# Second attention pass one tile later, one-hot batch at tile 3, earlier LayerNorm closings in a graph layer on one core

## The chip, the core and the metric

The kernel runs on one core of one Trainium2 chip. The metric is the device time of one execution in microseconds (us). TensorE (PE), VectorE (DVE), ScalarE (ACT), GpSimd (POOL) and SyncE (SP) each run a stream of their own, in order, and meet at semaphores.

## What is computed

The layer has 6250 nodes with 256 features, 100,000 edges of a graph convolution and 131,072 edges of a graph attention.

```python
xn = layernorm(x)
conv = relu(xn @ w0 + segment_sum((xn @ w1)[source], target))        # 100,000 edges
q, k = elu(xn @ Wq) + 1, elu(xn @ Wk) + 1                            # 8 heads of 32
attn = (q @ (k^T v per head)) / (q . sum(k)) @ Wproj + bproj         # linear attention
x2 = x + conv + attn
out = x2 + experts(layernorm(x2), gates from a graph attention)      # top 2 of 4 experts
```

## The kernel before

**Stages.** The nodes lie in NB = 49 blocks of 128. First (0 to 283 us) VectorE sorts the convolution's edges by target, as 128 x 1024 keys; its sort is a generator, `sort_keys` (L608), which gives control back after every step, and the loop at L653 counts the steps. The first 55 steps (0 to 54) exchange pairs within rows, two minima/maxima a step (L588, L589). After them TensorE turns the keys fourteen times (`turn_keys`, L1376, L1383), ScalarE moves halves back (`evict_half`, L1175) and VectorE goes on (`order_turned`, L591). Beside the sort, ScalarE makes the LayerNorm's statistics (`statistics`, L1188): 49 sums, then, once VectorE has given the mean (L656), 49 sums of squares; VectorE closes the variance (L659), ScalarE takes the root (L1202), VectorE the reciprocal and the bias (L662, L663). These three closings stand in the loop at steps 32, 48 and 50. Then come `block_a` on ScalarE and TensorE: normalise a block (L1208), transpose (L1365), project (L1370), evict, store. Fourteen blocks (EARLY_BLOCKS) stand ahead of the first turn on both engines, three ahead of each later one.

**Conv stage** (283 to 1463 us). The sorted edges make 832 tiles of 128, in GROUPS = 104 groups of G = 8. For each tile n, POOL gathers 128 rows of the messages with an indirect DMA (L531) into one of 16 buffers, once tile n - 16 is through TensorE (`conv_psum`); TensorE multiplies them by a one-hot matrix (`conv_tile`, L1425, L1431) into one of three banks, once VectorE has added tile n - 3; VectorE adds the result to the running sum (`conv_add`, L697, L703), after the addition of tile n - 1; ScalarE stores the sum to its block (`keep_run`, L1260, L1264). The one-hot matrices of a group are made in one VectorE instruction (`conv_onehots`, L691, L692), of 128 x 1024 elements from two SBUF inputs, into one of two buffers, one group ahead.

Beside the tiles each engine does other work at fixed tiles k of each group g, written by hand in four loops (VectorE L841, ScalarE L1268, TensorE L1509; SP loads x transposed, `load_xt`, each load two blocks after the projection that frees its buffer):

- one step of the sort of the second edge list on VectorE at k = 1, 4 and 7 until group 59;
- groups 0 to 48, first attention pass: key and value projections on TensorE (k = 1, 3), `exps_b` and `evict_v` on ScalarE (k = 3, 5), `elu` on VectorE (k = 6); `add_bias` (L718, L721; 1792 elements) at k = 3 of every seventh group;
- from group PASS2 = 51 on, second pass, for block u = g - 51: `project_q` (TensorE), `exps_b` (ScalarE), `elu` (VectorE, L711, L716), `attend` (TensorE, L1477), `normalisers` and `scale_heads` (VectorE, L737 to L742), `transpose_att` (TensorE), `evict_att` (ScalarE, L1258), `project_att` (TensorE), `add_attention` (VectorE, L754), spread over three groups;
- from group SEARCH_AT = 61 on, in a cycle of 6 tiles, a search in the second sorted list: `find_rows` (VectorE, tile 1 of the cycle, L789, L790), `select_rows` (TensorE, tiles 2 and 3, L1494, L1498), `count_rows` (VectorE, tiles 4 and 5, L798).

The waits that tie the second pass together are few: `project_q(u)` waits until `add_attention(u - 2)` has read the shared bank 4, and for `elu` of the block before; `attend(u)` waits for `elu(u)` and for `evict_att(u - 1)`; `transpose_att` for `scale_heads`; `project_att(u)` for `evict_att(u)` and for `elu(u + 1)`, which reads the same bank.

```python
def project_att(u):
    pe.wait_ge(att_ready, u + 1)
    if u + 1 < NB:
        pe.wait_ge(elu_ready, NB + u + 2)
    chunks(ps[:, 4, D:2 * D], cut(attT, P), cut(w_p, D)).then_inc(proj_psum, 1)
```

**Behind the conv stage** come scatters (from 1499 us), the graph attention's sums with the experts beside them (to about 2650 us), and the merge and the output. All wait for the last tile.

## Time and profile before

| | |
|---|---|
| median of 3 runs | 2860.32 us (2854.43 to 2862.56) |
| the profiled execution | 2852.98 us, span 2851.2 us |
| mean TensorE clock granted in it | 0.878 of full speed |
| PE / DVE / ACT / POOL busy | 72% / 74% / 30% / 64% of the span |
| instructions | 34308 |

Times in the trace are us from the span's start; in groups of instructions the mean of one is in ns. A bracket behind a row is the idle time of the engine just ahead of that instruction, and what ended it. L12 is line 12 of the kernel. "issue" is time in which an engine waited for nothing that the profile shows. Busy shares average over stages with different limits, so a stage is read by itself.

### The profile page before, as it was taken

What the parts mean: (1) busy time and instruction counts of PE and PEld (TensorE: products, weight loads), DVE (VectorE), ACT (ScalarE), POOL (GpSimd) and SP (SyncE); (2) the same over time, 40 slices, a digit from 0 to 9 for tenths busy, and PEclk for the clock granted to TensorE, in tenths of its full rate; (3) what the DMA queues carried; (4) which work ended last, traced back from release to release, by engine and by line L of the source; (5) the groups of instructions that cost most, each with busy time, mean ns of one, the idle gap of its engine ahead of it and who ended that gap; (6) DMA issues with size and microseconds to landing.
All of it is one profiled execution on the core that took longest, in us unless ns stands there. A gap on an engine that the chain in (4) does not pass through costs nothing.

```text
span 2851.2 us, 34308 instructions
## 1 busy us (share of the span) xinstructions
PE 2056.8 (72%) x9985; PEld 1568.2 (55%) x9985; DVE 2100.4 (74%) x4430; ACT 858.4 (30%) x2385; POOL 1813.2 (64%) x1799
## 2 busy tenths in 40 slices
PE   0774777877777676676659998999999999995400
PEld 0332444555544454454439887777777777774300
DVE  8588777777877777777774577777766777765679
ACT  4641333333333333333345232222222222221000
POOL 0000777777777776766637777777777777777510
PEclk9986788888887999999976999999999999997555
DMA  5331333333333333333351122222222221112136
GB/s 170 123 106 46 99 102 102 106 103 108 106 105 103 109 108 103 106 105 105 102 193 28 39 53 45 46 52 46 45 45 45 64 48 23 23 23 80 19 93 212
DMA packets 149592, 238.20 MB, mean 84 GB/s; under 512 B 44008, under 2 KB 109276, under 8 KB 149152
## 3 DMA queue, kind: packets, MB, share of 16 engines
q0 software_dynamic: 69728, 120.10, 17.9%
q1 hardware_dynamic: 79680, 115.90, 12.1%
q8 instruction: 84, 1.38, 0.2%
q14 instruction: 100, 0.82, 0.1%
HBM read 175.39 MB, written 60.45 MB: 83 GB/s over the span
## 4 chain that ended last, share of the span: by engine, by line
POOL 40%; DVE 20%; issue 17%; PE 14%; DMA 6%; ACT 3%; ACTq 1%; DVEq 0%; POOLq 0%
POOL work L531 37%; DMA work<-messages,work 6%; PE ps L1431 6%; PE ps L1370 5%; DVE work L703 4%; DVE x_sb L1165 3%; DVE acc L588 3%; DVE acc L589 2%; POOL first_target_terms L548 2%; ACT acc L1264 1%; PE ps L1498 1%; PE ps L1383 1%; ACT acc L1194 1%; DVE x_sb L754 1%; ACTq L1270 1%
## 5 line engine op out<-in xcount | busy, mean ns | idle before, releaser
L531 POOL DMA_INDIRECT work<-messages,work x832 | 885.8, 1065 | 566.9 <-DVE signal_word L689 276.2
L531 POOL DMA_INDIRECT work<-gat_rows,work x832 | 819.6, 985 | 253.5 <-issue 253.5
L1431 PE MATMUL ps<-work 128*128 128x256 f32 x1664 | 557.9, 440 | 158.6 <-DMA work<-messages,work 113.6
L1264 ACT ACTIVATE acc<-work 128x256 f32 x832 | 346.6, 417 | 792.1 <-DVE work L703 722.9
L703 DVE SCALAR_TENSOR_TENSOR work<-work,ps 128x256 f32<-128x256 f32 x831 | 396.6, 477 | 250.8 <-PE ps L1431 226.1
L1431 PEld LDWEIGHTS ps<-work 128*128 128x128 f32 x1664 | 310.3, 211 | 316.6 <-DMA work<-messages,work 211.1
L1370 PEld LDWEIGHTS ps<-acc,work 128*128 128x128 f32 x3136 | 399.5, 200 | 55.0 <-issue 7.9
L1328 ACT ACTIVATE work<-ps,b_col 128x128 f32<-128x128 f32 x784 | 224.1, 369 | 656.7 <-PE ps L1370 656.5
L1370 PE MATMUL ps<-acc,work 128*128 128x128 f32 x3136 | 399.0, 283 | 0.0
L1576 PE MATMUL ps<-work 128*128 128x256 f32 x1568 | 371.7, 380 | 0.8 <-ACT work L1328 0.8
L1601 PE MATMUL ps<-hrow,work 128*128 128x400 f32 (+1 forms) x768 | 302.5, 514 | 79.5 <-DVE work L1004 79.5
L1370 PE MATMUL ps<-work 128*128 128x256 f32 (+1 forms) x980 | 229.1, 367 | 145.7 <-DVE x_sb L754 76.9
L1576 PEld LDWEIGHTS ps<-work 128*128 128x128 f32 x1568 | 284.2, 191 | 31.6 <-ACT work L1328 1.0
L1370 PEld LDWEIGHTS ps<-work 128*128 128x128 f32 x980 | 171.2, 207 | 203.0 <-issue 94.5
L1004 DVE TENSOR_TENSOR work<-ps,work 128x400 f32<-128x400 f32 (+1 forms) x384 | 209.8, 562 | 18.9 <-PE ps L1601 10.3
L1601 PEld LDWEIGHTS ps<-hrow,work 128*128 128x128 f32 x768 | 140.1, 194 | 145.0 <-DVE work L1004 87.8
L1012 DVE TENSOR_REDUCE work<-work 128x16 f32<-128x784 f32 x192 | 186.2, 970 | 6.6
L922 DVE TENSOR_TENSOR work<-ps,work 128x256 f32<-128x256 f32 x148 | 62.5, 422 | 124.3 <-PE ps L1576 121.0
L953 DVE TENSOR_TENSOR work<-work 128x256 f32<-128x256 f32 x16 | 12.6, 789 | 161.5 <-DMA work<-gat_rows,work 161.4
L692 DVE TENSOR_TENSOR work<-iota_h,work 128x1024 f32<-128x1024 f16 x104 | 127.4, 1225 | 0.0
L1370 PE MATMUL ps<-acc 128*128 128x512 f32 x196 | 103.0, 653 | 0.0
L977 DVE TENSOR_TENSOR_SCAN work<-work 128x64 f32<-128x64 f32 x320 | 94.7, 368 | 2.1
(282 smaller groups left out, 2285.4 us busy)
## 6 DMA issues: line engine op xcount, KB each, us to landing
experts_out<-work SPq DMA_DIRECT2D x37, 512.0 KB, 2.7
work<-experts_out SPq DMA_DIRECT2D x37, 512.0 KB, 4.9
work<-messages,work POOLq DMA_INDIRECT x832, 2.8
work<-gat_rows,work POOLq DMA_INDIRECT x832
work<-x_n_t SPq DMA_DIRECT2D x98, 128.0 KB, 2.2
running_sums<-work SPq DMA_DIRECT2D x16, 768.0 KB, 4.6
x_n_t<-acc SPq DMA_DIRECT2D x49, 128.0 KB, 1.8
messages<-acc SPq DMA_DIRECT2D x49, 128.0 KB, 1.7
```

The lines of the kernel that those rows point to most:

```text
L531: gp.indirect_dma_start(out=dest, out_offset=None, in_=table, in_offset=bass.IndirectOffsetOnAxis(ap=column, axis=0)).then_inc(arrived, 16)
L692: V.tensor_tensor(oh[g % 2].rearrange("p (a b) -> p a b", b=P), iota_h[:].rearrange("p (a b) -> p a b", a=1).broadcast_to((P, G, P)), dlo[ ...
L703: V.scalar_tensor_tensor(run[n % R_RING], run[(n - 1) % R_RING], same[:, n:n + 1], ps[:, 5 + n % BANKS, 0:D], ALU.mult, ALU.add).then_inc( ...
L977: st.did(V.tensor_tensor_scan(o[:, f], f4[:, h], x, o_old[:, f, CW - 1:CW] if c else 0.0, ALU.mult, ALU.add))
L1004: ins = V.tensor_tensor(picked3[:, :, a:b], ps[:, 4 + (2 * n + h) % 3, 0:(b - a) * HW].rearrange("p (t r) -> p r t", r=HW), hi_mask[:, i * ...
L1012: do(V.tensor_reduce(R[c % R_BUFS][:, at:at + HW], picked3, AX.X, ALU.add))
L1264: A(acc[:, bass.ds(at, D)], run[n % R_RING], ACT.Copy).then_inc(conv_kept, 1)
L1328: ins = A(hT[n % 2][:, c * P:(c + 1) * P], ps[:, n % 2, c * P:(c + 1) * P], ACT.Gelu, bias=b1_col[:, e * FC + c:e * FC + c + 1])
L1370: ins = M(out, left[c], right[c], start=(c == 0), stop=(c == C - 1))
L1431: M(ps[:, 5 + n % BANKS, 0:D], oh[n // G % 2][:, n % G * P:(n % G + 1) * P], rows[n % ROWS_RING], start=True, stop=True).then_inc(conv_psu ...
L1576: ins = M(ps[:, 2 + n % 2, 0:D], hT[n % 2][:, f * P:(f + 1) * P], w2[:, (e * FC + f) * D:(e * FC + f + 1) * D], start=(f == 0), stop=(f == ...
L1601: M(ps[:, 4 + (2 * n + h) % 3, 0:(b - a) * HW], made_oh[n // 2 % 2][:, n % 2 * P:(n % 2 + 1) * P], hrow3[:, a:b, 0:HW], start=True, stop=T ...
```

## The change

Three parts. The LayerNorm's closings go from steps 32, 48 and 50 to steps 15, 36 and 38. The one-hot batch of the next group goes from tile 0 to tile 3. In the second attention pass `project_q` goes from tile 1 to 2, `exps_b` from 3 to 4, `elu` from 5 to 6, `attend` from tile 7 to tile 0 of the next group, `normalisers` and `scale_heads` from 1 to 2, `transpose_att` from 3 to 4, `project_att` from 6 to 7; `evict_att` (5) and `add_attention` (0) stay. No instruction is added or removed.

```diff
@@ VectorE, sort of the convolution's edges
             for step, _ in enumerate(sort_keys(c_srt)):
-                if step == 32:
+                if step == 15:
                     dve.wait_ge(a_stats, NB)
                     V.tensor_scalar(nmean[:], sums[:], -1 / D, None, ALU.mult).then_inc(mean_ready, 1)
-                if step == 48:
+                if step == 36:
                     dve.wait_ge(a_stats, 2 * NB)
                     V.tensor_scalar(ssq[:], ssq[:], 1 / D, EPS, ALU.mult, ALU.add).then_inc(var_ready, 1)
-                if step == 50:
+                if step == 38:
                     dve.wait_ge(std_ready, 1)
...
@@ VectorE, conv stage
                     conv_add(n)
-                    if k == 0 and g + 1 < GROUPS:
+                    if k == 3 and g + 1 < GROUPS:
                         conv_onehots(g + 1)
...
                     if k == 0 and 0 <= u - 2 < NB:
                         add_attention(u - 2)
-                    if k == 1 and 0 <= u - 1 < NB:
+                    if k == 2 and 0 <= u - 1 < NB:
                         normalisers(u - 1)
                         scale_heads(u - 1)
-                    if k == 5 and 0 <= u < NB:
+                    if k == 6 and 0 <= u < NB:
                         elu(NB + u)
@@ ScalarE
-                    if k == 3 and 0 <= u < NB:
+                    if k == 4 and 0 <= u < NB:
                         exps_b(NB + u)
                     if k == 5 and 0 <= u - 1 < NB:
                         evict_att(u - 1)
@@ TensorE
                     u = g - PASS2
-                    if k == 1 and 0 <= u < NB:
+                    if k == 0 and 0 <= u - 1 < NB:
+                        attend(u - 1)
+                    if k == 2 and 0 <= u < NB:
                         project_q(u)
-                    if k == 3 and 0 <= u - 1 < NB:
+                    if k == 4 and 0 <= u - 1 < NB:
                         transpose_att(u - 1)
-                    if k == 6 and 0 <= u - 1 < NB:
+                    if k == 7 and 0 <= u - 1 < NB:
                         project_att(u - 1)
-                    if k == 7 and 0 <= u < NB:
-                        attend(u)
```

## Rows read from the trace of the kernel before

**Rows 1.** Page, chain that ended last, shares of the span by engine.

```profile
POOL 40%; DVE 20%; issue 17%; PE 14%; DMA 6%; ACT 3%; ACTq 1%; DVEq 0%; POOLq 0%
```

**Rows 2.** Timeline, 31 to 117 us: start, duration, engine, line, operation, [idle before].

```profile
31.03 0.19 ACT L1194 ACTIVATION_READ_ACCUMULATOR acc<-x_sb 128x1 f32 x1
...
57.01 0.18 DVE L656 TENSOR_SCALAR nmean<-sums 128x49 f32<-128x49 f32 x1
57.22 0.51 ACT L1194 ACTIVATE acc<-x_sb,nmean 128x256 f32<-128x256 f32 x1 [26.01 <-DVE nmean L656]
...
81.45 0.19 DVE L659 TENSOR_SCALAR ssq<-ssq 128x49 f32<-128x49 f32 x1 [3.10 <-ACT acc L1194]
82.73 0.25 ACT L1202 ACTIVATE std<-ssq 128x49 f32<-128x49 f32 x1
84.82 1.09 ACT L1208 ACTIVATE acc<-x_sb,nbias,rstd 128x256 f32<-128x256 f32 x2 [1.84 <-DVE nbias L663]
...
115.30 0.87 PE ps L1383 x8
116.70 0.69 DVE L605 TENSOR_TENSOR acc<-ps,acc 128x512 f32<-128x512 f32 x1 [25.81 <-ACT acc L1180]
```

**Rows 3.** Groups on POOL, 283 to 844, then 976 to 1459 us: busy, mean ns.

```profile
L531 POOL DMA_INDIRECT work<-messages,work x392 | 442.0, 1128 | 395.3 <-DVE signal_word L689 276.2 <-issue 81.0 <-PE ps L1431 38.1
L531 POOL DMA_INDIRECT work<-messages,work x344 | 341.6, 993 | 142.4 <-PE ps L1431 87.1 <-issue 55.2
```

**Rows 4.** Timeline of POOL and DVE, 360 to 363 and 409 us.

```profile
360.47 1.22 DVE L692 TENSOR_TENSOR work<-iota_h,work 128x1024 f32<-128x1024 f16 x1
360.69 1.82 POOL L531 DMA_INDIRECT work<-messages,work  x1 [0.30 <-issue]
362.82 1.29 POOL L531 DMA_INDIRECT work<-messages,work  x1 [0.30 <-issue]
...
409.40 2.65 POOL L531 DMA_INDIRECT work<-messages,work  x1 [0.30 <-issue]
```

**Rows 5.** Stretch 976 to 1459 us: busy (instructions) by engine, PEclk, DMA share, GB/s.

```profile
976.00:1459.00 483.00, 332.92 (x1673) 237.57 (x1673) 374.54 (x1000) 164.78 (x424) 340.88 (x344) 0.99 0.37 104
```

**Rows 6.** Timeline of DVE: the batches for groups 62 and 99.

```profile
994.37 1.28 DVE L692 TENSOR_TENSOR work<-iota_h,work 128x1024 f32<-128x1024 f16 x1
...
1414.88 1.22 DVE L692 TENSOR_TENSOR work<-iota_h,work 128x1024 f32<-128x1024 f16 x1
```

**Rows 7.** Timeline, 1199 to 1211 us, from one batch to the next.

```profile
1199.07 1.28 DVE L692 TENSOR_TENSOR work<-iota_h,work 128x1024 f32<-128x1024 f16 x1
1200.27 0.41 DVE L754 TENSOR_TENSOR x_sb<-x_sb,ps 128x256 f32<-128x256 f32 x1
1200.60 0.47 DVE L703 SCALAR_TENSOR_TENSOR work<-work,ps 128x256 f32<-128x256 f32 x1
1200.83 1.13 PE L1370 MATMUL ps<-work 128*128 128x128 f32 x8 [1.94 <-DVE x_sb L754]
1200.99 0.15 DVE L737 TENSOR_SCALAR work<-ps 128x8 f32<-128x8 f32 x1
1201.95 0.28 DVE L789 TENSOR_SCALAR work<-iota_f,firstb 128x128 f16<-128x128 f32 x1
1202.53 0.47 DVE L703 SCALAR_TENSOR_TENSOR work<-work,ps 128x256 f32<-128x256 f32 x1
...
1206.32 0.28 DVE L711 TENSOR_SCALAR work<-work 128x256 f32<-128x256 f32 x1
1206.98 0.74 DVE L798 TENSOR_SCALAR_CACHE_REDUCE work<-ps,tcol 128x512 f16<-128x512 f32 x1
1207.26 1.13 PE L1370 MATMUL ps<-work 128*128 128x256 f32 x4 [1.58 <-ACT work L1258]
...
1208.22 0.59 PE L1431 MATMUL ps<-work 128*128 128x256 f32 x2
...
1210.23 1.22 DVE L692 TENSOR_TENSOR work<-iota_h,work 128x1024 f32<-128x1024 f16 x1
```

## The prediction

> **What bounds the kernel now.** I read the chain that ended last, the start of the timeline, the gather groups, and one group of the second attention pass. The chain gives most of its time to POOL's gathers at L531 [rows 1]. Two parts of it are touched by the change.
>
> The first is the LayerNorm. ACT finishes the 49 sums at 31.22 us (31.03 + 0.19), but VectorE issues the mean only at 57.01, after step 32 of the sort; ACT idles 26.01 us and starts the squares at 57.22. The variance follows at 81.45, with VectorE now waiting 3.10 us, and normalisation starts at 84.82 [rows 2]. The fourteen early blocks then run back to back on TensorE until the first turn of the keys at 115.30, for whose result VectorE stands idle 25.81 us [rows 2]. After that the sort and its turns run in series until the gathers may start.
>
> The second is the conv stage. A gather that nothing holds takes 0.945 us plus 0.30 us to the next, so eight tiles take 9.97 us. In groups 0 to 48 there is no other gap: 392 gathers average 1.128 us, 0.183 above 0.945, and the 0.30 us pauses are all the idle time there is behind the start (81.0 + 38.1 = 119.1 us, 392 x 0.30 = 117.6) [rows 3]. So POOL sets this part, at 11.4 us a group. The excess is 392 x 0.183 = 71.7 us. Its source shows in rows of both engines [rows 4]: a gather that starts 0.22 us after a one-hot batch takes 1.82 us, one in a sort step 1.29, one in a bias addition 2.65. Each lasts 0.945 us beyond about the end of the VectorE instruction.
>
> The Trainium skill (SBUF — State Buffer, Who interferes with whom) states that a VectorE instruction with two SBUF inputs contends with a GpSimd instruction that reads SBUF, and infers that tensor_tensor leaves descriptor generation alone. This case's trace agrees with the first (0.88 us of stretch [rows 4]); by the second the batch could be put anywhere for nothing, the first pass's term below would be 0, and these 71.7 us would not exist.
>
> From 976 to 1459 POOL waits: 142.4 us idle less 344 x 0.30 = 103.2 leaves 39.2 us, beside 344 x 0.048 = 16.5 us of stretch [rows 3]. VectorE is busy 78% and TensorE 69% of it [rows 5], so neither is full; they wait for each other. Batches 62 and 99 are 420.5 us and 37 groups apart, 11.37 us a group [rows 6].
>
> **LayerNorm closings.** They remove no instruction. One step is 1.326 us (the mean is issued 33 steps and 43.7 us after the first pair). Step 15 closes 17 steps before step 32: 57.01 - 22.55 = 34.46 us, 3.2 us after the last sum, so VectorE waits for nothing. Squares start at 34.67 and take their 24.2 us (57.22 to 81.43): 58.87. Step 36 closes at 57.01 + 4 x 1.326 + 0.11 = 62.43, 3.5 us later, so no wait either; the standard deviation is there 1.53 us later (82.98 - 81.45), before step 38 needs it at +2.6. Normalisation starts 3.37 us after the variance, at 65.80 instead of 84.82: **-19.0 us** [rows 2]. The early blocks end at 96.3 instead of 115.3; VectorE, freed of its 3.10 us, reaches the turn at about 87.8 and still waits, some 7 us instead of 25.81. So all 19.0 pass to the turn and to the first gather. The cover is 3.2 and 3.5 us: a later x would cost one for one. The stores of the blocks go to a queue that is empty then.
>
> **One-hot batch at tile 3, first pass.** The batch (1.22 us) is the same; what can change is which gather starts inside it. The addition for a tile starts about 4.3 us after its gather, so an operation behind the addition meets the gather four later at 0.21 us [rows 4]. Ahead of the batch now stand the sort steps of tiles 4 and 7; ahead of it then those of tiles 7 and 1. Each stretches a gather between by up to 0.35 and moves the next back. A gather's place in an operation is 0.21, plus what the gathers between were stretched, less what VectorE is late; it is held to the end of the half of the sort step (0.56 and 1.20) or of the batch (1.09). Stepping round the group: tile 1, place 0.21, held 0.35; batch, place 0.21 + 0.35 = 0.56, held 0.53; tile 4, VectorE late by 0.33 behind the batch, place 0.21 + 0.35 + 0.53 - 0.33 = 0.76, held 0.44; tile 7, place 0.21 + 0.53 + 0.44 = 1.18, held none; and tile 1 again at 0.21. Together 1.32 us a group. Now it is (71.7 - 7 x 1.70) / 49 = 1.22. That costs 49 x 0.1 = 5 us. The bias addition, every seventh group, follows the batch directly: the gather held by the batch leaves, the next starts 1.25 us later inside the bias and is held about 0.65 instead of 1.70: -7 us. Together **-2 us**. The bounds: each batch held 0.2 more or less and sort steps as much together, 49 x 0.3 = 15 us either way; I keep -15 to +12.
>
> **Second pass.** Costs from start to start [rows 7]: addition 0.40, batch 1.20, attention add 0.33, normalise and scale 0.96, find 0.58, elu 0.66, count 0.67; the tile's result is there 0.63 us after it starts on TensorE, a tile takes 0.44 of its queue. TensorE's query projection at tile 1 waits 1.94 us for the attention add, which stands behind the batch, and the output projection at tile 6 waits 1.58 us for evict_att and elu; then come tile 7 (0.96 later) and tile 0 [rows 7]. Laying these costs in the order of the old code over the three group forms (the search repeats every 6 tiles, so every 3 groups) gives 11.17, 11.6 and 11.46 us; the trace has 11.16 for the first (1199.07 to 1210.23) [rows 7] and 3 x 11.37 = 34.1 for three [rows 6], so the costs hold.
>
> The same for the new order, from the addition of tile 0. Form A: attention add 0.40; addition 1 at 0.88 (TensorE has attend first), find, addition 2 at 1.86, normalise, additions and batch to 4.80, addition 4, count, addition 5, count, addition 6, elu ends 8.07; output projection 8.13 to 9.09; tile 0 after it, 9.72. The query projection, at tile 2 from 1.12 us, no longer waits. Form B: counts at tiles 2 and 3 and find at 5; elu ends 9.26, projection to 10.29, a selection 0.43, tile 0: 11.35. Form C: addition 5 waits for a tile behind a selection until 7.26; elu ends 9.26; VectorE and TensorE both reach 10.93. Sum 32.0 for three, 10.67 a group, against POOL's floor of 9.97 plus the batch's stretch: 0.43 if gathers fall evenly over it, 0.88 if each falls where it does in [rows 4], so 10.4 to 10.85. I take 10.8.
>
> In groups 51 to 60 the sort goes on. The same count gives 10.5 us, under POOL's 11.15 (9.97 and 1.2 of stretch), so POOL is at group 61 at 977.5 instead of 976 [rows 5]. Now VectorE falls behind in these groups until all 16 buffers are full, which holds POOL from then on; in the new order it doesn't, and the end is POOL's: 977.5 + 39 x 10.8 + 4 x 10.6 = 1441.1, so the last gather starts 1.25 us sooner, at 1439.9. It starts just ahead of 1459 now [rows 5]: **-18.9 us**. With 10.5 a group it is -31, with 11.2 it is -4. The transfers of x are issued one group ahead, as before, and attention on each queue is moved as a whole; behind the later output projection stands tile 0, which is in the count. TensorE's clock, 0.99 here [rows 5], is the uncertain cover.
>
> **Sum.** 19.0 + 2 + 18.9 = 40 us. The profiled execution is 2852.98 (span 2851.2), 7.3 below the median 2860.32; the difference carries over: 2860.3 - 40 = **2820 us**.
>
> **Rivals.** (B) The stall only moves: project_att at tile 7 leaves tile 0 alone behind it, and the group stays near 11.3. For it: form B is 11.35 in my own count. Against: A and C aren't. Then 19 + 2 + 3 (what groups 51 to 60 give): about 2836. (C) Gathers mostly miss the batch and the first pass gains: 19 + 12 + 25 = 56, 2804. (D) Gathers lock to the batch: held 0.88 each, up from 0.5, in the first pass (+19) and POOL at 10.9 after it (-15): about 2845. (E) Slower: the same lock where every sort step, too, catches its gather at the start of its first half (0.5 instead of about 0.25, three a group, 147 in all: +37); with +19 from the batch and nothing won in the second pass, -19 + 56 = +37, 2897. It decides where the first pass loses more than the closings' 19 us: from 0.39 us more a group over 49 groups on (1.85 instead of 1.46). Against: of the groups now, the stretch averages half of that case. (F) The closings don't bring normalisation forward: only if the sums end after 34.46, which they don't.
>
> **Chances.** The forecast as a whole 0.50 (2808 to 2834), B 0.17, C 0.17, D 0.12, E 0.02, F and others 0.02. The range 2803 to 2843 takes in B and C. A measurement of this kernel can tell 0.3%, 8.6 us: faster by more 0.95, within 0.03, slower 0.02.
>
> **What would show it.** Normalisation (L1208) at 65.8 and the first gather at 264.2, else the first step is wrong. Gathers of the first pass at 1.128 us on average, within 0.03. The query projection without its wait in the second pass; batches about 10.8 us apart; POOL's waits there down from 39 to under 20 us, and stretch up. If TensorE's clock there falls to 0.9, its part of each form grows and B comes true.

## The result, and the profile after

The change makes the kernel faster: 2823.34 us (median of 4 runs, 2814.5 to 2827.59) against 2857.38 us for the kernel before in the same comparison (4 runs, 2852.48 to 2862.56); the ratio is 0.9877, with a 95% interval of 0.9846 to 0.9908. The prediction was 2820 us, 2803 to 2843. The total is within 4 us of it, but of the three terms of its sum only one came as said: one was some eight times too small, and of the third hardly anything came.

| | after |
|---|---|
| the profiled execution | 2814.5 us, span 2812.8 us |
| mean TensorE clock granted in it | 0.869 of full speed |

The profiled execution is the fastest of the four. The others stand at 2823 to 2828, so the trace accounts for 38.4 us of span (2851.2 - 2812.8) where the medians differ by 34.

The chain that ended last in the kernel after, by engine, beside [rows 1]:

```profile
POOL 38%; DVE 20%; issue 16%; PE 16%; DMA 7%; ACT 2%; ACTq 1%; DVEq 0%; POOLq 0%
```

POOL gives up two points and TensorE takes two; no other share moves by more than one. The timeline of the start, as in [rows 2]:

```profile
34.43 0.18 DVE L656 TENSOR_SCALAR nmean<-sums 128x49 f32<-128x49 f32 x1
34.65 0.51 ACT L1194 ACTIVATE acc<-x_sb,nmean 128x256 f32<-128x256 f32 x1 [3.48 <-DVE nmean L656]
...
62.35 0.18 DVE L659 TENSOR_SCALAR ssq<-ssq 128x49 f32<-128x49 f32 x1
...
65.74 1.09 ACT L1208 ACTIVATE acc<-x_sb,nbias,rstd 128x256 f32<-128x256 f32 x2 [2.93 <-DVE nbias L663]
...
95.61 1.04 PE L1383 MATMUL ps<-ident,acc 128*128 128x128 f32 x8
...
97.17 0.69 DVE L605 TENSOR_TENSOR acc<-ps,acc 128x512 f32<-128x512 f32 x1 [9.40 <-ACT acc L1180]
```

VectorE waits for no statistics any more. Normalisation is at 65.74 instead of 84.82, the turn on TensorE at 95.61 instead of 115.30, and of VectorE's 25.81 us ahead of its result 9.40 are left. POOL's groups, beside [rows 3], for groups 0 to 48, 49 to 60 and 61 to 103 (busy, mean ns | idle before, and what ended it):

```profile
L531 POOL DMA_INDIRECT work<-messages,work x392 | 426.1, 1087 | 374.6 <-DVE signal_word L689 255.5 <-issue 75.3 <-PE ps L1431 43.9
...
L531 POOL DMA_INDIRECT work<-messages,work x96 | 103.4, 1077 | 29.2 <-issue 15.8 <-PE ps L1431 13.4
...
L531 POOL DMA_INDIRECT work<-messages,work x344 | 347.3, 1010 | 134.6 <-PE ps L1431 67.9 <-issue 66.7
```

How to read them against [rows 3]. The first gather waits 255.5 us for L689 instead of 276.2: **-20.7 us**. The first pass takes 426.1 + 75.3 + 43.9 = 545.3 us instead of 442.0 + 119.1 = 561.1: **-15.8 us**, all of it in the mean of a gather (1.087 instead of 1.128). From group 61 on it is 347.3 + 134.6 = 481.9 instead of 341.6 + 142.4 = 484.0: **-2.1 us**. Groups 49 to 60 (1.2 us more) and what lies behind the last gather (1.0 us less) make up the rest.

In that last stretch idle time beyond the 0.30 us a gather fell from 39.2 to 31.4 us, and stretch rose from 16.5 to 344 x (1.010 - 0.945) = 22.4. One group form shows why so little came of it. First TensorE, VectorE and POOL in the timeline of the kernel after:

```profile
1206.32 0.60 PE L1431 MATMUL ps<-work 128*128 128x256 f32 x2
...
1210.50 0.19 PE L1494 MATMUL ps<-pcol,work 128*128 128x1 f16 x1 [2.64 <-DVE work L790]
1210.55 1.01 PE L1498 MATMUL ps<-work 128*128 128x512 f16 x2
...
1211.35 1.06 PE L1431 MATMUL ps<-work 128*128 128x256 f32 x2
...
1212.21 1.91 PE L1370 MATMUL ps<-work 128*128 128x256 f32 x4
...
1215.87 0.48 DVE L703 SCALAR_TENSOR_TENSOR work<-work,ps 128x256 f32<-128x256 f32 x1 [2.93 <-PE ps L1431]
1216.10 0.94 POOL L531 DMA_INDIRECT work<-messages,work  x1 [2.10 <-PE ps L1431]
```

and the same time by stretches (columns as in [rows 5]):

```profile
1192.61:1202.34 9.73, 7.26 (x41) 5.64 (x40) 8.71 (x27) 3.88 (x10) 7.34 (x8) 1.00 0.38 108
1202.34:1210.50 8.16, 5.25 (x32) 3.74 (x30) 6.98 (x19) 2.81 (x8) 6.38 (x6) 0.95 0.42 115
1210.50:1216.20 5.70, 5.70 (x16) 4.07 (x17) 1.77 (x5) 1.00 (x3) 2.94 (x4) 0.50 0.33 93
1216.50:1220.00 3.50, 2.96 (x19) 2.41 (x18) 3.40 (x12) 1.25 (x3) 2.56 (x4) 1.00 0.36 107
```

The first line is form A from one tile 0 to the next, at the full clock. In form B TensorE has waited 2.64 us for `find_rows`; from 1210.50 the granted clock is 0.50 (1.2 GHz) for 5.7 us. TensorE is busy all of that time: a tile's pair takes 1.06 us instead of 0.60, the output projection 1.91. VectorE stands 2.93 us for it, then POOL 2.10 us. The whole stretch from group 61 on, beside [rows 5]:

```profile
940.60:1422.40 481.80, 358.57 (x1664) 262.60 (x1662) 371.69 (x996) 163.30 (x424) 347.31 (x344) 0.89 0.37 105
```

TensorE is busy some 25 us longer than in [rows 5] (358.57 against 332.92, for nearly the same number of instructions) because its clock is 0.89 instead of 0.99, while VectorE is busy a little less (371.69 against 374.54).

### The profile page after: what moved, and what is told of

The parts are those of the page before. It is cut to its first block, busy times and chain, and to the rows that moved or that the text cites. A ratio compares the mean times of both kernels' runs of the same rounds, so it can differ in the third digit from the quotient of the medians.

```text
span 2812.8 us, 34308 instructions
## 1 busy us (share of the span) xinstructions
PE 2065.9 (73%) x9985; PEld 1584.4 (56%) x9985; DVE 2099.7 (75%) x4430; ACT 855.5 (30%) x2385; POOL 1803.9 (64%) x1799
## 4 chain that ended last, share of the span: by engine, by line
POOL 38%; DVE 20%; issue 16%; PE 16%; DMA 7%; ACT 2%; ACTq 1%; DVEq 0%; POOLq 0%
POOL work L531 36%; DMA work<-messages,work 7%; PE ps L1431 7%; PE ps L1370 5%; DVE work L703 4%; DVE x_sb L1165 3%; DVE acc L588 3%; DVE acc L589 2%; POOL first_target_terms L548 2%; PE ps L1498 2%; ACT acc L1264 1%; DVE work L798 1%; PE ps L1383 1%; ACTq L1270 1%; PE ps L1452 1%
## 5 line engine op out<-in xcount | busy, mean ns | idle before, releaser
L531 POOL DMA_INDIRECT work<-messages,work x832 | 876.9, 1054 | 538.5 <-DVE signal_word L689 255.5
L1431 PEld LDWEIGHTS ps<-work 128*128 128x128 f32 x1664 | 311.5, 212 | 352.3 <-DMA work<-messages,work 215.8
L1576 PEld LDWEIGHTS ps<-work 128*128 128x128 f32 x1568 | 284.5, 192 | 31.4 <-ACT work L1328 0.6
L1370 PE MATMUL ps<-work 128*128 128x256 f32 (+1 forms) x980 | 237.5, 378 | 53.2 <-DVE work L716 52.4
L1370 PEld LDWEIGHTS ps<-work 128*128 128x128 f32 x980 | 184.7, 216 | 94.5 <-issue 44.6
```

The source lines that it names most:

```text
L531: gp.indirect_dma_start(out=dest, out_offset=None, in_=table, in_offset=bass.IndirectOffsetOnAxis(ap=column, axis=0)).then_inc(arrived, 16)
L1370: ins = M(out, left[c], right[c], start=(c == 0), stop=(c == C - 1))
L1431: M(ps[:, 5 + n % BANKS, 0:D], oh[n // G % 2][:, n % G * P:(n % G + 1) * P], rows[n % ROWS_RING], start=True, stop=True).then_inc(conv_psu ...
L1576: ins = M(ps[:, 2 + n % 2, 0:D], hT[n % 2][:, f * P:(f + 1) * P], w2[:, (e * FC + f) * D:(e * FC + f + 1) * D], start=(f == 0), stop=(f == ...
```

## The experiments

All medians are of 4 or 5 runs, against the kernel before on the same chip (its own median was 2856.73 us beside runs 1 to 4, 2857.87 beside runs 5 to 8, 2857.41 beside runs 9 to 11 and 2862.28 beside run 12). To compare them, the table has three numbers out of the one trace that each kernel has, worked out as in the last section: the stretch of the 392 gathers of groups 0 to 48, that is 392 x (mean - 0.945 us); and for the 344 gathers of groups 61 to 103, POOL's time (busy and idle) and the clock granted to TensorE. POOL's floor there is 344 x 1.245 = 428.3 us.

| kernel | median us | ratio, 95% interval | stretch to group 48 | POOL's time from group 61 | granted clock there |
|---|---|---|---|---|---|
| before | | | 71.7 | 484.0 | 0.99 |
| after | 2823.34 | 0.9877 [0.9846, 0.9908] | 55.7 | 481.9 | 0.89 |
| 1, closings alone | 2839.11 | 0.9939 [0.9926, 0.9953] | 70.6 | 486.7 | 0.98 |
| 2, batch alone | 2884.63 | 1.0096 [1.0081, 1.0111] | 57.2 | 525.0 | 0.86 |
| 3, attention alone | 2841.88 | 0.9951 [0.9937, 0.9964] | 71.7 | 471.7 | 0.91 |
| 4, one wait filled | 2821.44 | 0.9871 [0.9856, 0.9886] | 58.8 | 477.2 | 0.92 |
| 5, find earlier | 2816.52 | 0.9859 [0.9844, 0.9874] | 55.3 | 478.3 | 0.88 |
| 6, batch back from group 51 | 2814.36 | 0.9846 [0.9833, 0.9860] | 59.6 | 473.0 | 0.91 |
| 7, as 6, find earlier | 2783.65 | 0.9746 [0.9732, 0.9759] | 61.9 | 443.8 | 0.98 |
| 8, three waits filled | 2795.89 | 0.9783 [0.9765, 0.9801] | 60.8 | 456.2 | 0.98 |
| 9, as 7, one-hots by tile to group 50 | 2760.45 | 0.9655 [0.9640, 0.9671] | 39.6 | 445.0 | 0.97 |
| 10, as 9, in all groups | 2787.43 | 0.9749 [0.9725, 0.9773] | 35.7 | 483.2 | 0.90 |
| 11, as 6, one matmul more | 2792.09 | 0.9766 [0.9750, 0.9781] | 64.3 | 449.8 | 0.97 |
| 12, as 7, batch at tile 2 | 2793.52 | 0.9765 [0.9746, 0.9785] | 63.5 | 445.0 | 0.98 |

### One part at a time

**Run 1**, the closings of the change and nothing else.

```diff
-                if step == 32:
+                if step == 15:
...
-                if step == 48:
+                if step == 36:
...
-                if step == 50:
+                if step == 38:
```

> The kernel before with the closings at steps 15, 36 and 38 alone. My theory: normalisation starts at 65.8 us and the first gather at about 262.5 instead of 283.2, and nothing else moves: 20 us (19 to 21) below the kernel before, ratio 0.993; gathers of groups 0 to 48 stretched by 72 us in all as before, search stage 34.1 us per three groups. Rival (part of the gain of the first pass comes with the earlier start, through another phase of the gathers): first pass at 11.1 us a group and 30 us or more below before.

Measured 2839.11, 17.6 us less, a little short of the 19 to 21 expected. The theory holds in kind: normalisation is at 65.69, the first gather waits 259.3 us for L689 instead of 276.2 (16.9 less) and starts at 266.29 and not at 262.5, and the first pass keeps its stretch (70.6).

**Run 2**, the batch alone.

```diff
-                    if k == 0 and g + 1 < GROUPS:
+                    if k == 3 and g + 1 < GROUPS:
                         conv_onehots(g + 1)
```

> The kernel before with the one-hot batch at tile 3 alone. My theory: the whole gain of the first pass (16 us in the changed kernel) is the batch's: groups 0 to 48 at 11.1 us instead of 11.46, sum of the stretch 56 us instead of 72. In the second pass the query projection's wait for the attention add goes from 1.94 to under 0.9 us, so groups of the search stage take 10.5 to 11.0 us and the kernel gains 16 + 5 to 25 us. Rival (the second pass stays at 34.1 us for three groups whatever is moved): 16 us below before, ratio 0.994.

Measured 2884.63, 27.9 us more, where both the theory and its rival had a gain. The theory was right on the first pass: it gains 14.5 us, nearly as in the kernel after, so that gain is the batch's own. It was wrong behind it: from group 61 on POOL takes 41 us more. Groups of TensorE in that stretch:

```profile
L1370 PE MATMUL ps<-work 128*128 128x256 f32 x168 | 63.4, 513 | 74.9 <-ACT work L1258 74.9
...
L1494 PE MATMUL ps<-pcol,work 128*128 128x1 f16 x49 | 8.8, 180 | 35.2 <-DVE work L790 35.2
```

In the kernel before, the same groups have 55.9 us of idle time and a mean of 412 ns, and 23.7 us. One of the waits, and the clock granted ahead of it and behind:

```profile
1185.68 2.07 PE L1370 MATMUL ps<-work 128*128 128x256 f32 x4 [2.91 <-ACT work L1258]
```

```profile
1165.50:1185.68 20.18, 13.73 (x75) 10.00 (x73) 17.21 (x48) 7.41 (x20) 14.47 (x17) 0.98 0.37 111
1185.68:1191.50 5.82, 5.82 (x17) 4.21 (x18) 1.22 (x3) 0.83 (x2) 1.85 (x2) 0.50 0.20 53
```

In the old order the batch at tile 3 stands on VectorE shortly ahead of what the output projection at tile 6 needs, the eviction `evict_att` at tile 5 and `elu`. In every third group the projection now waits some 2.9 us, for `evict_att` (L1258), and the clock is at 0.50 behind the wait shown. By which path the batch delays that eviction was not followed.

**Run 3**, the attention alone, on all three engines (the last hunks of the change; of VectorE's and TensorE's these).

```diff
-                    if k == 5 and 0 <= u < NB:
+                    if k == 6 and 0 <= u < NB:
                         elu(NB + u)
...
-                    if k == 6 and 0 <= u - 1 < NB:
+                    if k == 7 and 0 <= u - 1 < NB:
                         project_att(u - 1)
```

> The kernel before with the second attention pass moved by one tile alone. My theory: first gather and first pass as before (283.2; 11.46 us a group). With the batch still at tile 0 the query projection at tile 2 has its attention add at 2.0 us, so it waits little; form B (find at tile 5, select at tile 6) leaves TensorE waiting over 2.5 us and its granted clock falls to 0.5 behind that, 13 us or more for that group, three groups at 34 us: the same time as before within 3 us. Rival (no clock involved, the moved projections are just as serial): also the same time, but the clock stays at 1.0 through the group. If the moves alone gain over 5 us, both are wrong.

Measured 2841.88, 15 us less; POOL takes 471.7 us instead of 484.0 from group 61 on. Both expectations missed: there is a gain, though less than the 18.9 us that the prediction gave the second pass. The clock is 0.91 here, against 0.99 in the kernel before, but it falls elsewhere than expected: not in form B, but behind the output projection's wait for `elu`, of 1.94 to 2.07 us, in 11 of 13 cases.

The three alone sum to -17.6 + 27.9 - 15.0 = -4.7 us; together they give -34. The part that isn't a sum is the batch's: in the search stage it costs 41 us beside the old order of the attention (525.0 - 484.0) and 10 beside the new (481.9 - 471.7).

### Is it the clock?

**Run 4**, the kernel after with matmuls of no use ahead of the selection of form B, which waited 2.64 us.

```diff
+FILL = 5
...
                         if at == 2 and b < NB:
+                            if k == 6:
+                                for _ in range(FILL):
+                                    M(ps[:, 2, BANK // 2:BANK], ident[:], w_q[:, 0:D], start=True, stop=True)
                             select_rows(b, 0)
```

> The changed kernel with five matmuls (about 2.2 us at full clock) into an unused half bank ahead of the selection at tile 6, one group in three: work added, none removed. Clock theory: TensorE no longer idles 2.64 us there, the clock stays at 1.0, form B takes 11.4 us instead of 13.5, three groups 32.0 to 32.5 instead of 34.16, and the kernel is 12 to 18 us faster than the changed one (about 2808, ratio to before 0.982 to 0.984). Rival (the order alone makes form B 13.5 us long): the same time or up to 5 us slower, form B still over 13 us.

Measured 2821.44: nothing won beyond the spread of its runs (2817.13 to 2822.93). In form B the long wait and the fall of the clock are gone, but in form A, where TensorE waits 2.12 us for `elu`, the clock now falls after 6 of 13 waits; in the kernel after it does so after one of 13. One of the six (over the 4 us from this row on the clock was 0.60):

```profile
1206.84 2.04 PE L1371 MATMUL ps<-work 128*128 128x256 f32 x4 [2.12 <-DVE work L717]
```

**Run 8**, the same with all three long waits filled: 4 such matmuls ahead of the selection of form B, 3 in the form with the selection at tile 4, 3 ahead of the output projection in form A.

```diff
+FILL = {6: 4, 4: 3}
...
                     if k == 7 and 0 <= u - 1 < NB:
+                        if g >= SEARCH_AT and (g - SEARCH_AT) % 3 == 0:
+                            for _ in range(3):
+                                M(ps[:, 2, BANK // 2:BANK], ident[:], w_q[:, 0:D], start=True, stop=True)
                         project_att(u - 1)
...
                         if at == 2 and b < NB:
+                            if k in FILL:
+                                for _ in range(FILL[k]):
+                                    M(ps[:, 2, BANK // 2:BANK], ident[:], w_q[:, 0:D], start=True, stop=True)
                             select_rows(b, 0)
```

> The kernel after with matmuls of no use ahead of TensorE's three long waits of the search stage (4 ahead of the one that held 2.64 us, 3 in the form with the selection at tile 4, 3 ahead of the output projection where it waited 2.12 us). They take no result away and only fill waits. Theory: the falls of the granted clock make the stage slow, so with all three filled the clock is at 1.00 all through, three groups take 32 to 32.8 us instead of 34.1, and the time falls by 13 to 25 us, to about 2803. Rival: the order of the work alone sets 34 us (VectorE's chain), whatever the clock: then the clock stands at 1.00 and the time stays within 4 us of 2822.

Measured 2795.89, 27 us less than the kernel after, with 10 matmuls more in every three groups. The stretch from group 61 on, by engine and by POOL's group:

```profile
950.80:1406.90 456.10, 378.28 (x1904) 285.04 (x1904) 372.16 (x990) 164.75 (x427) 351.42 (x344) 0.98 0.39 111
```

```profile
L532 POOL DMA_INDIRECT work<-messages,work x344 | 351.4, 1022 | 104.8 <-issue 77.7 <-PE ps L1432 27.1
```

POOL's idle time is 104.8 us where 103.2 is the least: it waits for nobody, and 344 x (1.022 - 0.945) = 26.5 us of stretch are what is left above its floor. The rival, that the order of the work sets 34 us for three groups whatever the clock, is out: three groups take 3 x 456.2 / 43 = 31.8 us.

### Where the batch should stand

**Run 6**, the kernel after with the batch at tile 0 again from group 51 on.

```diff
-                    if k == 3 and g + 1 < GROUPS:
+                    if k == (3 if g < PASS2 else 0) and g + 1 < GROUPS:
```

> The kernel after, with the one-hot batch at tile 3 in groups 0 to 50 alone and at tile 0, as before the change, from group 51 on. Theory: the batch at tile 3 wins about 15 us in the first pass and loses in the search stage what the attention moves would win there, so the parts now add: first gather 20 us earlier, 15 us less stretch up to group 48, 10.8 us a group in groups 51 to 60 and 11.0 in groups 61 to 98 as with the attention moves alone. Together 47 us less than the kernel before, about 2810, 12 us less than the kernel after. Rival: the loss in the search stage comes from where the gathers stand when it begins (set by the first pass), not from the batch's place in it: then the stage stays at 11.2 us a group and the time at 2822.

Measured 2814.36, some 9 us less than the kernel after (ratios 0.9846 and 0.9877, whose intervals overlap). The stage is run 3's (473.0 us against 471.7) and not the kernel's after (481.9), so by these traces the batch's place decides there, not what the first pass left. The parts add up to 43.5 us where 47 were expected: the first pass won 12 us here and not 15.

**Run 11**, run 6 with one matmul of no use in every third group.

```diff
                     if k == 7 and 0 <= u - 1 < NB:
+                        if g >= SEARCH_AT and (g - SEARCH_AT) % 3 == 0:
+                            M(ps[:, 2, BANK // 2:BANK], ident[:], w_q[:, 0:D], start=True, stop=True)
                         project_att(u - 1)
```

> The kernel with the batch at tile 0 from group 51 on (2814.36 us), plus one matmul of no use ahead of the output projection in every third group, where TensorE waits 1.94 to 2.07 us and its granted clock then mostly falls to 0.50. Nothing else changes. Theory: the wait shrinks to 1.6 us, the clock stays at 1.00, and the stage goes from 11.03 to 10.4 us a group: 2790, 20 to 27 us less for one matmul more in three groups. Rival: find's place, not the clock, made the gain of the run with find one tile earlier: then the time stays within 5 us of 2814.

Measured 2792.09, 22 us less for work that nobody needs, and close to the theory's 2790. Run 6, then run 11, from group 61 on:

```profile
947.10:1420.00 472.90, 360.16 (x1663) 261.37 (x1663) 372.66 (x996) 162.56 (x422) 337.96 (x344) 0.91 0.38 107
```

```profile
948.90:1398.50 449.60, 342.50 (x1688) 246.16 (x1687) 370.58 (x996) 163.90 (x425) 344.96 (x344) 0.97 0.39 112
```

TensorE runs 25 instructions more and is busy 17.7 us less. The rival is out too: `find_rows` stands where it stood. What the filled wait gives back is the clock, 0.97 instead of 0.91.

**Run 5**, the kernel after with `find_rows` at tile 0 of the search's cycle.

```diff
-                        if at == 1 and b < NB:
+                        if at == 0 and b < NB:
                             find_rows(b)
```

> The kernel after with the rows' search (find) one tile earlier: in the group form where TensorE waits 2.64 us for it and the granted clock then falls to 0.50, the wait ends 0.5 to 0.9 us sooner. Theory: the clock stays at 1.00 in that form, which then takes 11.4 us instead of 13.5; if no other form takes the fall over, the stage goes from 34.1 to about 32 us for three groups and the time falls by 20 to 27 us, to about 2798. Rival (as the filled wait showed): the fall turns up behind TensorE's next longest wait, of about 2.1 us for elu in another form, and the time stays within 5 us of 2822.

Measured 2816.52: between the two, nearer the rival's 2822 than the theory's 2798. In form B the wait is 2.02 us instead of 2.64 and the clock still falls (0.57 to 0.64 over the 4 us behind it). It now falls after all 13 of the 2.12 us waits for `elu` too.

**Run 7**, run 6 with that same edit.

```diff
-                    if k == 3 and g + 1 < GROUPS:
+                    if k == (3 if g < PASS2 else 0) and g + 1 < GROUPS:
...
-                        if at == 1 and b < NB:
+                        if at == 0 and b < NB:
```

> As the run before it (batch at tile 3 up to group 50, at tile 0 behind), with the rows' search (find) one tile earlier. Theory: TensorE's waits for find end up to 0.9 us sooner, fewer of them are followed by a lower granted clock, and the stage goes from 11.0 to about 10.8 us a group: 6 to 8 us less than that run. Rival: find, moved ahead of an addition, holds up that addition, which TensorE waits for, so the wait only moves: within 3 us of it, with as many stretches at a granted clock of 0.50.

Measured 2783.65, 31 us less than run 6, four times what the theory said. POOL's group from group 61 on:

```profile
L531 POOL DMA_INDIRECT work<-messages,work x344 | 339.0, 985 | 104.8 <-issue 61.5 <-PE ps L1431 43.3
```

With both edits POOL waits for nobody (104.8 again) at a clock of 0.98. A group takes 443.8 / 43 = 10.32 us, of which 9.97 are POOL's floor. I had priced the removed stalls alone and not that with them the stage passes to another bound. TensorE's wait for `elu` in every third group is 1.94 to 2.03 us here, against 1.94 to 2.07 in run 6, but the clock falls after 2 of 13, against 11 of 13. Why so few here isn't shown.

### What stretches the gathers

**Run 9**, run 7 with the one-hots of groups 1 to 51 made tile by tile, from one SBUF input and a column of scalars.

```diff
+            dlo_f = tgt[:, 0:CONV_NT]
+            do(V.tensor_copy(dlo_f, dlo))
...
+            def conv_onehot(n):
+                at = n % G * P
+                ins = V.tensor_scalar(oh[n // G % 2][:, at:at + P], iota_h[:], dlo_f[:, n:n + 1], None, ALU.is_equal)
+                if n % G == G - 1:
+                    ins.then_inc(conv_oh, 1)
...
-                    if k == (3 if g < PASS2 else 0) and g + 1 < GROUPS:
+                    if g < PASS2:
+                        conv_onehot(n + G)
+                    if k == 0 and PASS2 <= g < GROUPS - 1:
                         conv_onehots(g + 1)
```

> As the run with batch at tile 0 from group 51 on and find one tile earlier (2783.65 us), but in groups 0 to 50 the one-hots of the next group are made tile by tile, eight operations of 128 columns with one SBUF input beside a column of scalars, in place of one batch with two SBUF inputs. Theory: the batch stretches the gathers only because it reads two SBUF inputs; then its 23.4 us of stretch in the first pass go, and some of the 6.1 us in the bias additions behind it, and the first pass has 33 to 40 us of stretch instead of 62.3: 2750 to 2762 us. Rival: any long read or write of SBUF by VectorE stretches them: then the same or more stretch, and eight operations of 0.2 to 0.3 us hold VectorE up besides: 2780 to 2800.

Measured 2760.45, 23 us less than run 7 and the fastest of all, 97.0 us under the kernel before. POOL's group to group 48, then VectorE's one-hots in that stretch:

```profile
L531 POOL DMA_INDIRECT work<-messages,work x392 | 409.9, 1046 | 378.0 <-DVE signal_word L689 258.8 <-issue 83.2 <-PE ps L1441 36.0
```

```profile
L699 DVE TENSOR_SCALAR work<-iota_h,work 128x128 f32<-128x128 f16 x386 | 115.6, 299 | 0.0
```

VectorE works longer on them (8 x 0.299 = 2.39 us a group instead of 1.22) and the kernel is faster, as POOL bounds this part. Stretch falls from 61.9 to 39.6 us. Each gather's stretch can be put down to the VectorE instruction that runs 0.2 us after the gather's start: in run 7 the batch has 23.6 us of it, the sort steps (L588, L589) 27.9 and the bias additions 6.1; in run 9 the new operations have none, and the other two, with two SBUF inputs each, still have 25.1 and 8.7.

**Run 10**, the same in all groups, with the column of scalars in float16 as it lies there, where run 9 had made a float32 copy of it.

```diff
-            dlo_f = tgt[:, 0:CONV_NT]
-            do(V.tensor_copy(dlo_f, dlo))
...
-                ins = V.tensor_scalar(oh[n // G % 2][:, at:at + P], iota_h[:], dlo_f[:, n:n + 1], None, ALU.is_equal)
+                ins = V.tensor_scalar(oh[n // G % 2][:, at:at + P], iota_h[:], dlo[:, n:n + 1], None, ALU.is_equal)
...
-                    if g < PASS2:
+                    if g + 1 < GROUPS:
                         conv_onehot(n + G)
-                    if k == 0 and PASS2 <= g < GROUPS - 1:
-                        conv_onehots(g + 1)
```

> As the run before it, with the one-hots tile by tile in all groups (the scalars in float16). Theory: the search stage's 13 us of stretch go as well, 10.33 to 10.0 us a group: 10 to 13 us less than that run. Rival: in the search stage VectorE is busy 85% of a group of 10.33 us, and eight operations of 0.28 us instead of one of 1.13 add 1.1 us to a group; VectorE is then late, TensorE's waits grow past 2.02 us, its granted clock falls, and a group takes 11 us or more: 25 us or more above that run.

Measured 2787.43, 27 us more than run 9: the rival's case, with its price. The scalars' type is not what costs: up to group 48 one operation takes 302 ns on average here and 299 in run 9. From group 61 on the stretch is nearly nothing, and POOL waits all the same:

```profile
L531 POOL DMA_INDIRECT work<-messages,work x344 | 327.9, 953 | 155.5 <-PE ps L1438 96.7 <-issue 58.8
```

VectorE is busy 25 us more there than in run 9, TensorE waits 2.71 us for `elu` in every third group, and its clock is 0.90. The same edit wins 23 us where POOL is the bound and loses 27 where VectorE had little time to spare (it was busy 371 of 445 us in run 9).

**Run 12**, run 7 with the batch at tile 2 in groups 0 to 50.

```diff
-                    if k == (3 if g < PASS2 else 0) and g + 1 < GROUPS:
+                    if k == (2 if g < PASS2 else 0) and g + 1 < GROUPS:
```

> As the run of 2783.65 us (batch at tile 3 up to group 50, at tile 0 behind, find one tile earlier), with the batch at tile 2 in groups 0 to 50. Seven kernels with the batch at tile 3 there have 56 to 65 us of stretch up to group 48, three with it at tile 0 have 71 to 72. Theory: at tile 0 the batch stands between the sort steps of tiles 7 and 1, so VectorE is late for one or the other and its operations meet the gathers again at the worst place; at tile 2 or 3 it has a step close by on one side only, so tile 2 gives 56 to 65 us too, and the time is 2778 to 2790. Rival: only what follows the batch counts (at tile 0 a sort step follows one tile behind, at tile 3 too, at tile 2 two behind), or the place is chance: then the stretch lies outside 54 to 67 us, at 70 or more, and the time at 2793 or more.

The stretch, 63.5 us, is in the theory's band, the time of 2793.52 in the rival's; by the ratios, 0.9765 [0.9746, 0.9785] and 0.9746 [0.9732, 0.9759], it can't be told from run 7. Tile 0 is the worst of the three places, but that a sort step on both sides makes it so isn't shown.

## Why the prediction was right in its total, and where it was wrong

**Closings: right.** 19.0 us forecast, 20.7 in the profile, 17.6 by the medians of run 1. Normalisation was forecast at 65.80 and is at 65.74, the first gather at 264.2 and is at 262.5; in the ten other kernels with the early closings it is at 264.1 to 266.3, so 1.6 to 3.8 of the 20.7 us may be this one execution's. The remaining wait ahead of the turn is 9.40 us and not "some 7"; the prediction's own numbers give 25.81 + 3.10 - 19.0 = 9.9.

**Batch in the first pass: the term was mis-sized.** 2 us forecast, 15.8 measured in the kernel after; the eight kernels with the batch at tile 3 there (the kernel after, runs 2, 4 to 8 and 11) have 55.3 to 64.3 us of stretch against 70.6 to 71.7 in the three with it at tile 0. So 6 to 16 us, from code that is the same in this part: most within the bound of 15 us, the kernel after just past it. The sign named for it, a gather of 1.128 us on average within 0.03, failed with 1.087. The step that failed is "stepping round the group": it takes one place per operation as the place of every group. It had the bias addition fall to 0.65 us; by the gathers that start under it, it fell from 1.57 to 1.01. It held the batch's gather for 0.53 us; that is 0.35 in the kernel after and 0.52 before. It held the gathers of the sort steps for 0.35 + 0.44 = 0.79 us a group; by the instruction that runs 0.2 us after a gather's start that is 27.5 / 49 = 0.56 in the kernel after and 30.5 / 49 = 0.62 before. In [rows 4] the gather that meets the batch starts 0.22 us after it, and of the first 50 batches 16 have theirs between 0.20 and 0.25, but the rest lie anywhere from -0.07 to 1.12. In the kernel after they lie anywhere from -0.10 to 1.15, with one cluster at 0.85, where little is held. Why the cluster moved there is open; run 12 was meant to tell and did not.

**Second pass: the term failed, and rival B came true.** 18.9 us forecast, 2.1 measured. The walk was right where the clock was: form A was forecast at 9.72 us and took 9.73, form C at 10.93 and took 10.90 (1181.71 to 1192.61). Form B was forecast at 11.35 and took 13.53 (1202.34 to 1215.87). Three groups took 34.16 us (the sum of the three) instead of 32.0, and 34.1 before. The step that failed is that the costs of [rows 7], taken at a clock of 1.00, were used for an order in which the clock is 0.89. The text had the condition right ("If TensorE's clock there falls to 0.9, its part of each form grows and B comes true"; it is 0.89), but it did not follow TensorE's idle time through its own three forms. The query projection did lose its wait, as forecast, but the selection's wait grew. Three groups of TensorE over the stage, in the kernel before, then after:

```profile
L1370 PE MATMUL ps<-work 128*128 128x128 f32 x320 | 45.2, 284 | 61.3 <-DVE x_sb L754 61.3
L1370 PE MATMUL ps<-work 128*128 128x256 f32 x168 | 48.6, 412 | 55.9 <-ACT work L1258 55.9
L1494 PE MATMUL ps<-pcol,work 128*128 128x1 f16 x49 | 8.6, 175 | 23.7 <-DVE work L790 23.7
```

```profile
L1370 PE MATMUL ps<-work 128*128 128x128 f32 x320 | 42.2, 275 | 0.0
L1370 PE MATMUL ps<-work 128*128 128x256 f32 x164 | 56.4, 477 | 45.1 <-DVE work L716 44.3 <-ACT work L1258 0.7
L1494 PE MATMUL ps<-pcol,work 128*128 128x1 f16 x49 | 8.7, 178 | 52.2 <-DVE work L790 52.2
```

In form A the output projection now waits 2.12 us, for `elu`. In form B the selection stands at tile 6, where the output projection no longer stands ahead of it, and it waits 2.64 us. In the kernel before the longest wait that comes back in every third group is 1.94 us, and after none of the 12 did the clock fall.

Runs 4, 8 and 11 show the mechanism: useless matmuls in the waits give 22 to 27 us where all long repeated waits are filled, and nothing clear of the spread where one is left. With the clock at 0.98 the kernel after's own order takes 456.2 / 43 = 10.6 us a group (run 8). The forecast of 10.8 at the full clock was thus fair, and the bound then is POOL, as it said: the batch's stretch was put at 0.43 to 0.88 us a group, and all stretch is 26.5 / 43 = 0.62. Of the signs named for this term, the query projection's wait went; POOL's waits fell from 39.2 to 31.4 us and not under 20, and groups 61 to 99 are 11.20 us apart and not 10.8.

**Groups 51 to 60: right.** 11.15 us a group forecast from POOL; POOL's 80 gathers of these groups take 11.13 us a group, and 11.01 before.

**The total** was near by luck, because two errors cancelled: 14 us too little in one term, 17 too much in the other. The kernel after is rival B's second pass with rival C's first pass, each of them given 0.17, and the terms measured, 20.7 + 15.8 + 2.1 = 38.6 us, are what the profile shows.

**What stretches a gather.** The one-hot batch stretches a gather while it reads two SBUF inputs; made with one input and a column of scalars, it no longer does. In run 9 the 57 gathers up to group 48 that have one of the new operations running 0.2 us after their start average 0.948 us, and none takes over 0.951. The new operations are also shorter, 0.28 us instead of 1.22; one of that length with two inputs was not run, but a gather held to the end of such an operation would take over 1.14 us. The Trainium skill (SBUF — State Buffer, Who interferes with whom) states that a VectorE instruction with two SBUF inputs contends with a GpSimd instruction that reads SBUF. Run 9 agrees, with 22 us less stretch.

## What to carry to other kernels

Before an order by hand is judged by busy time, follow TensorE's own waits through every form of it: here a wait of 2.64 us had 5.7 us at half the clock behind it, which made the group some 2 us longer, and in another order one useless matmul in a wait of some 2 us won 22 us. A stage that two in-order engines share is priced with the clock that its waits leave, and then by the next bound (here POOL's floor of 9.97 us a group), since in run 7 taking the last stalls away was worth four times what the stalls alone were priced at. Where POOL issues indirect DMAs back to back, VectorE's instructions with two SBUF inputs are paid for in POOL's time; give them one input and scalars, but only where VectorE has the time.

## What was not expected of the hardware

- **The granted clock has no simple edge in the length of a wait.** These are the waits of TensorE that come back in every third group from group 61 on, and after how many the clock was under 0.70 over the next 4 us; after all others it was 1.00.

| kernel | wait, us | falls |
|---|---|---|
| before | 1.94 | 0 of 12 |
| run 6 | 1.94 to 2.07 | 11 of 13 |
| run 7 | 1.94 to 2.03 | 2 of 13 |
| after | 2.12 | 1 of 13 |
| run 4 | 2.12 | 6 of 13 |
| run 5 | 2.12 | 13 of 13 |
| run 5 | 2.02 | 12 of 12 |
| after | 2.64 to 2.88 | 11 of 12 |
| run 10 | 2.71 | 10 of 13 |

One wait each in the kernel before and in run 6, and the 4 us behind it:

```profile
1098.48 1.13 PE L1370 MATMUL ps<-work 128*128 128x128 f32 x8 [1.94 <-DVE x_sb L754]
1098.48:1102.48 4.00, 3.71 (x22) 2.87 (x23) 2.52 (x9) 1.70 (x5) 2.21 (x3) 1.00 0.38 109
```

```profile
1104.96 1.88 PE L1370 MATMUL ps<-work 128*128 128x256 f32 x4 [1.94 <-DVE work L716]
1104.96:1108.96 4.00, 4.00 (x14) 3.22 (x15) 2.02 (x5) 0.46 (x2) 3.09 (x4) 0.57 0.35 100
```

What decides between them stays open.
- **The hold works in both directions.** In run 9 an operation with one SBUF input that starts within a gather can itself be long: here 0.42 us instead of 0.28, starting 0.57 us after the gather.

```profile
501.65 0.95 POOL L531 DMA_INDIRECT work<-messages,work  x1 [0.30 <-issue]
...
502.22 0.42 DVE L699 TENSOR_SCALAR work<-iota_h,work 128x128 f32<-128x128 f16 x1
```

It ends 0.99 us after the gather began. Of the 408 operations 45 are long, from 0.36 to 0.52 us, and all 45 start within a gather; 40 of those gathers take 0.94 or 0.95 us and so are not stretched. The Trainium skill (SBUF — State Buffer, Who interferes with whom) states that in a mode that takes both ports whichever engine comes first holds the other off. These rows fit it, though no row tells the mode.
- **The same code in the same stage differs by 9 us** of stretch between kernels that only differ behind it or in when they start (55.3 to 64.3 us to group 48). Each has one trace, so how much of that is the kernel's and how much the single execution's is not shown. Run 10's five runs span 22.6 us (2777.54 to 2800.14).
